# Attention stage of a graph network: first layernorm moved within the loop, y rows stored by 128 nodes, one-hot by one VectorE comparison

**Profiler page.** One profiled execution on the slowest core, in us unless ns is written; L12 is line 12 of the kernel. 1 busy time (PEld: TensorE's weight loads), 2 busy tenths in 40 slices (PEclk: granted clock), 3 DMA queues, 4 the chain that ended last, 5 costly groups with the idle time before them and its releaser, 6 DMA issues.

```text
span 2997.3 us, 69714 instructions
## 1 busy us (share of the span) xinstructions
PE 2841.4 (95%) x18353; PEld 2298.6 (77%) x18353; DVE 2168.0 (72%) x5137; ACT 1857.7 (62%) x4171; POOL 1825.3 (61%) x1901
## 2 busy tenths in 40 slices
PE   5759999999999998999999989999999899999998
PEld 4657777777777757888888878888888677777776
DVE  5238888888888855666666556666666699999998
ACT  2437877878888864555555545555555466666666
POOL 1047655555555107777777667777777677777772
PEclk9979999999999998999999999999999999999999
DMA  8975655555555427888888768888887688888885
GB/s 263 373 236 156 177 157 161 165 162 167 159 163 164 118 79 208 235 239 234 237 235 236 215 205 238 236 236 236 236 236 223 194 220 221 221 219 218 219 218 151
DMA packets 552626, 619.54 MB, mean 207 GB/s; under 512 B 70802, under 2 KB 445128, under 8 KB 552370
## 3 DMA queue, kind: packets, MB, share of 16 engines
q1 hardware_dynamic: 438808, 467.67, 51.8%
q0 software_dynamic: 61936, 124.72, 17.3%
q10 hardware_dynamic: 51744, 25.70, 2.9%
HBM read 411.58 MB, written 206.21 MB: 206 GB/s over the span
## 4 chain that ended last, share of the span: by engine, by line
PE 34%; POOL 30%; issue 18%; DVE 6%; DMA 5%; ACT 5%; DVEq 1%; POOLq 1%; SPq 1%; ACTq 0%
POOL rows_b L1384 29%; DMA hs_table<-hs_out 4%; PE bank L985 3%; PE bank L1004 3%; PE bank L996 3%; PE bank L1014 3%; PE bank L1010 3%; PE bank L990 3%; PE bank L986 3%; PE bank L1492 2%; PE bank L1500 2%; PE bank L1484 2%; PE bank L1507 2%; PE bank L1509 2%; DVE fstats L1609 2%
## 5 line engine op out<-in xcount | busy, mean ns | idle before, releaser
L1384 POOL DMA_INDIRECT rows_b<-y_table,idx_b x1416 | 1347.1, 951 | 604.7 <-issue 414.8
L967 POOL DMA_INDIRECT frows_b<-hs_table,fidx_b x472 | 468.6, 993 | 473.8 <-DVE fpre_b L1162 229.6
L1626 DVE TENSOR_TENSOR pre_b<-bank,rows_b 128x512 f32<-128x512 f32 x354 | 243.6, 688 | 239.8 <-issue 159.8
L1484 PE MATMUL bank<-psi_dst_s,xt_b 128*128 128x128 f32 x2832 | 381.7, 279 | 26.2 <-DMA xt_b<-xT 12.7
L1492 PE MATMUL bank<-z_b,to_slot 128*128 128x128 f32 x2832 | 384.3, 279 | 4.1 <-DVE pre_b L1626 2.9
L1500 PE MATMUL bank<-to_node,m_b 128*128 128x128 f32 x2832 | 375.8, 276 | 3.7 <-ACT m_b L1562 2.7
L1550 ACT COPY agg_b<-bank 128x424 f32<-128x424 f32 x354 | 182.3, 515 | 312.0 <-PE bank L1500 290.2
L1484 PEld LDWEIGHTS bank<-psi_dst_s,xt_b 128*128 128x128 f32 x2832 | 350.9, 195 | 29.1 <-issue 24.0
L1554 ACT ACTIVATE bank<-bank,phi_b_col 128x424 f32<-128x424 f32 x354 | 208.2, 588 | 258.7 <-PE bank L1509 258.6
L1492 PEld LDWEIGHTS bank<-z_b,to_slot 128*128 128x128 f32 x2832 | 346.8, 193 | 11.7 <-issue 9.3
L1640 DVE TENSOR_TENSOR xnew_b<-bank,xt_b 128x424 f32<-128x424 f32 x354 | 208.1, 588 | 199.5 <-ACT bank L1554 198.6
(11 more groups left out here) (162 smaller groups left out, 4993.3 us busy)
## 6 DMA issues: line engine op xcount, KB each, us to landing
dl_b<-dloc_d SPq DMA_DIRECT2D x354, 256.0 KB
xt_b<-xT SPq DMA_DIRECT2D x354, 212.0 KB
xT<-xnew_b SPq DMA_DIRECT2D x236, 212.0 KB
y_table<-yrow_b SPq DMA_DIRECT2D x236, 192.0 KB
fdl_b<-dloc_d SPq DMA_DIRECT2D x118, 256.0 KB, 3.4
xt_in<-in_xT SPq DMA_DIRECT2D x98, 256.0 KB, 4.9
hs_table<-hs_out ACTq DMA_DIRECT2D x98, 256.0 KB, 6.8
fx_b<-in_xT SPq DMA_DIRECT2D x118, 212.0 KB, 3.0
```

Source lines behind the costliest of these rows:

```text
L967: nc.gpsimd.indirect_dma_start(frows_b[:, i.slot(AHEAD), k, :], None, hs_table, bass.IndirectOffsetOnAxis(ap=fidx_b[:, i.slot(AHEAD), k:k ...
L1384: nc.gpsimd.indirect_dma_start(rows_b[:, i.slot(UNROLL), k, :], None, table, bass.IndirectOffsetOnAxis(ap=idx_b[:, i.slot(UNROLL), k:k + 1 ...
L1484: last = nc.tensor.matmul(wide[0][:, b * D:(b + 1) * D], xt_b[:, i.slot(UNROLL), FROM[b]:FROM[b] + WIN], psi_dst_s[:, l, :], start=True, s ...
L1626: v.tensor_tensor(pre_b[:, j.slot(2), :], wide[1][:, 0:K * D], rows_b[:, j.slot(UNROLL), :, :].rearrange("p k d -> p (k d)"), ALU.add).the ...
```

**Timings so far.**

- time, median of 3 runs: 3000.14 us (2999.92 to 3000.48)
- the profiled execution: its time, its span: 2999.06 us, 2997.3 us
- TensorE (PE) busy over the span: 2841.4 us, 95%
- VectorE (DVE) busy: 2168.0 us, 72%
- ScalarE (ACT) busy: 1857.7 us, 62%
- GpSimd (POOL) busy: 1825.3 us, 61%
- mean granted TensorE clock: 0.982

**Computes.**

```python
# Layer 0: graph attention, 8 heads of 16, over 50000 edges (src, dst), dst sorted, 50000 nodes x 128
h_src, h_dst = x @ W_src, x @ W_dst                          # per head
e = leaky_relu(h_src[src] + h_dst[dst], 0.2)
s = einsum('ehd,hd->eh', e, attn)
alpha = exp(s - segment_max(s, dst)[dst]) / (segment_sum(exp(...), dst)[dst] + 1e-8)
out = segment_sum(h_src[src] * alpha, dst) @ W_out + b_out + x
out = layernorm(out) * gamma + beta                          # "first layernorm"
x1 = layernorm(x + out)                                      # "second layernorm"

# Layers 1 to 3: message passing, residual
inv_deg = 1 / max(degree(dst), 1)
for l in range(3):
    m = relu(concat(x[dst], x[src]) @ psi_w[l] + psi_b[l])
    agg = segment_sum(m, dst) * inv_deg
    x = relu(concat(x, agg) @ phi_w[l] + phi_b[l]) + x
out = layernorm(x1 + x @ dp_w + dp_b)
```

**Modification.**

- TensorE, ScalarE and VectorE each do their part of the first layernorm (batch i-11) earlier in the iteration: the averaging matmul ahead of hd and u, ln and exp ahead of the copy of hd, norm1 and sum1 ahead of fpre and fleaky.
- The spreading one-hot `fslot_b` is made by one comparison on VectorE at the head of its iteration; the two ScalarE activations, the scratch tile `near_b` and the semaphore between them go.
- The y matmuls take 128 nodes at a time instead of 106. `x1T_b` becomes a ring of 16 batches without gaps, so that a group of 128 nodes may span two batches; a batch then does the groups that its nodes complete (three or four), 391 in all where there were 472. They are stored by one DMA per batch where there were two.

```diff
--- before.py
+++ after.py
@@ -874,7 +874,6 @@
         frows_b = sb("frows_b", [SLOTS, AHEAD, K, D])
         fmask_b = sb("fmask_b", [LANES, 2, 4, SLOTS])
         fhd_b = sb("fhd_b", [WIN, 2, BS])
-        near_b = sb("near_b", [WIN, BS])
         fslot_b = sb("fslot_b", [WIN, 2, BS])
         fnode_b = sb("fnode_b", [SLOTS, 2, K, WIN])
         fpre_b = sb("fpre_b", [SLOTS, K * D])
@@ -900,8 +899,8 @@
         rs2_b = sb("rs2_b", [D, BN])
         norm1_b = sb("norm1_b", [D, BN])
         sum1_b = sb("sum1_b", [D, BN])
-        x1T_b = sb("x1T_b", [D, 4, BN])
-        fy_b = sb("fy_b", [CP, 4, CT, D])
+        x1T_b = sb("x1T_b", [D, AHEAD * BN])
+        fy_b = sb("fy_b", [SLOTS, 4, CT, D])
 
         hd_p, row_p, agg_p, c1_p, c2_p, var1_p, var2_p, turn_p = bank
         out_p = hd_p
@@ -920,8 +919,16 @@
         q_scored, q_ran_max, q_seg_max, q_shift, q_exp, q_ran_sum, q_seg_sum, q_turned, q_denom, q_inv, q_alpha = [sem("q_" + s) for s in (
             "scored", "ran_max", "seg_max", "shift", "exp", "ran_sum", "seg_sum", "turned", "denom", "inv", "alpha")]
 
-        def node_rows(table, i):
-            return table[bass.ds(i.n(0, BN), BN), :].rearrange("(c p) d -> p c d", p=CP)
+        def x1_cols(i):
+            return x1T_b[:, i.slot(AHEAD) * BN:(i.slot(AHEAD) + 1) * BN]
+
+        def chunks(i):
+            whole = (i.off + 1) * BN // SLOTS - i.off * BN // SLOTS
+            return whole + 1 if i.fixed and i.n() == BATCHES - 1 and BATCHES * BN % SLOTS else whole
+
+        def chunk_rows(table, i):
+            first = i.turn * (AHEAD * BN) + i.off * BN // SLOTS * SLOTS
+            return table[bass.ds(first, chunks(i) * SLOTS), :].rearrange("(c p) d -> p c d", p=SLOTS)
 
         def attend_sync(sp):
             def body(i):
@@ -946,15 +953,14 @@
                 b, d = i.back(16), i.back(18)
                 if b.live():
                     sp.wait_ge(h_x1, b.n(1))
-                    sp.dma_start(xT_l[0][:, bass.ds(b.n(0, BN), BN)], x1T_b[:, b.slot(4), :]).then_inc(h_x1_out[b.slot(4)], 16)
+                    sp.dma_start(xT_l[0][:, bass.ds(b.n(0, BN), BN)], x1_cols(b)).then_inc(h_x1_out[b.slot(4)], 16)
                 if d.live():
                     sp.wait_ge(h_yev, d.n(1))
-                    for lo, hi in PARTS:
-                        sp.dma_start(node_rows(y_table[0], d)[lo:hi, :, :], fy_b[lo:hi, d.slot(4), :, :]).then_inc(h_rows_out[d.slot(4)], 16)
+                    sp.dma_start(chunk_rows(y_table[0], d), fy_b[:, d.slot(4), 0:chunks(d), :]).then_inc(h_rows_out[d.slot(4)], 16)
             walk(sp, body, BATCHES, 18, reach=4, unroll=AHEAD)
             for s in range(4):
-                for o, stores in ((h_x1_out, 1), (h_rows_out, len(PARTS))):
-                    sp.wait_ge(o[s], 16 * stores * len(range(s, BATCHES, 4)))
+                for o in (h_x1_out, h_rows_out):
+                    sp.wait_ge(o[s], 16 * len(range(s, BATCHES, 4)))
 
         def attend_gpsimd(pool):
             def body(i):
@@ -988,6 +994,10 @@
                     pe.wait_ge(h_s2, b.n(1))
                     wait(pe, h_x1, b.n())
                     nc.tensor.matmul(c2_p[:, 0:BN], centre[:], sum1_b[:], start=True, stop=True).then_inc(h_c2, 1)
+                if a.live():
+                    pe.wait_ge(h_sq1, a.n(1))
+                    wait(pe, h_ln1, a.n())
+                    nc.tensor.matmul(var1_p[:, 0:BN], average[:], sq1_b[:], start=True, stop=True).then_inc(h_v1, 1)
                 if i.live():
                     pe.wait_ge(h_x_in[i.slot(8)], i.use(8, 1) * 16)
                     wait(pe, h_hdev, i.n())
@@ -1004,10 +1014,6 @@
                         last = nc.tensor.matmul(u_p[:, k * D:(k + 1) * D], fslot_b[:, j.slot(2), k * SLOTS:(k + 1) * SLOTS],
                                                 fhd_b[:, j.slot(2), k * D:(k + 1) * D], start=True, stop=True)
                     last.then_inc(h_u, 1)
-                if a.live():
-                    pe.wait_ge(h_sq1, a.n(1))
-                    wait(pe, h_ln1, a.n())
-                    nc.tensor.matmul(var1_p[:, 0:BN], average[:], sq1_b[:], start=True, stop=True).then_inc(h_v1, 1)
                 if b.live():
                     pe.wait_ge(h_sq2, b.n(1))
                     wait(pe, h_ln2, b.n())
@@ -1026,8 +1032,10 @@
                         pe.wait_ge(h_yev, c.n())
                     apart(pe)
                     wait(pe, h_hdev, c.n(14) if not c.fixed or c.n(14) < BATCHES else BATCHES)
-                    for t in range(CT):
-                        last = nc.tensor.matmul(out_p[0:CP, t * D:(t + 1) * D], x1T_b[:, c.slot(4), t * CP:(t + 1) * CP],
+                    for t in range(chunks(c)):
+                        lo = (c.off * BN // SLOTS + t) * SLOTS % (AHEAD * BN)
+                        size = min(SLOTS, BATCHES * BN - c.n(0, BN) // SLOTS * SLOTS - t * SLOTS) if c.fixed else SLOTS
+                        last = nc.tensor.matmul(out_p[0:size, t * D:(t + 1) * D], x1T_b[:, lo:lo + size],
                                                 psi_src_s[:, 0, :], start=True, stop=True)
                     last.then_inc(h_y, 1)
                 if scored.opens(Q):
@@ -1044,17 +1052,12 @@
                 shifts, summed = i.back(6), i.back(8)
                 if d.live():
                     act.wait_ge(h_y, d.n(1))
-                    wait(act, h_rows_out[d.slot(4)], d.use(4) * 16 * len(PARTS))
-                    nc.scalar.copy(fy_b[:, d.slot(4), :, :].rearrange("p c d -> p (c d)"), out_p[0:CP, :]).then_inc(h_yev, 1)
+                    wait(act, h_rows_out[d.slot(4)], d.use(4) * 16)
+                    nc.scalar.copy(fy_b[:, d.slot(4), 0:chunks(d), :].rearrange("p c d -> p (c d)"), out_p[:, 0:chunks(d) * D]).then_inc(h_yev, 1)
                 if summed.opens(Q):
                     act.wait_ge(q_turned, summed.use(Q, 1))
                     wait(act, q_inv, summed.use(Q))
                     nc.scalar.activation(denom[:], turn_p[:, 256:384], ACT.Identity, bias=tiny_col[:, 0:1]).then_inc(q_denom, 1)
-                if i.live():
-                    act.wait_ge(h_dl_in[i.slot(4)], i.use(4, 1) * 16)
-                    wait(act, h_slot, i.n())
-                    nc.scalar.activation(near_b[:], fdl_b[:, i.slot(4), :], ACT.Square, bias=iota_col[:, 0:1],
-                                         scale=-1.0).then_inc(h_near, 1)
                 if a.live():
                     act.wait_ge(h_c1, a.n(1))
                     wait(act, h_v1, a.n())
@@ -1063,25 +1066,22 @@
                     act.wait_ge(h_c2, b.n(1))
                     wait(act, h_v2, b.n())
                     nc.scalar.activation(sq2_b[:], c2_p[:, 0:BN], ACT.Square, bias=bias_c[:, 2:3]).then_inc(h_sq2, 1)
+                if a.live():
+                    act.wait_ge(h_v1, a.n(1))
+                    wait(act, h_r1, a.n())
+                    nc.scalar.activation(ln1_b[:], var1_p[:, 0:BN], ACT.Ln, bias=eps_col[:, 0:1]).then_inc(h_ln1, 1)
+                if a.live():
+                    act.wait_ge(h_ln1, a.n(1))
+                    wait(act, h_n1, a.n())
+                    nc.scalar.activation(rs1_b[:], ln1_b[:], ACT.Exp, scale=-0.5).then_inc(h_r1, 1)
                 if i.live():
                     act.wait_ge(h_hd, i.n(1))
                     wait(act, h_u, i.n(-1))
                     nc.scalar.copy(fhd_b[:, i.slot(2), :], hd_p[:, 0:BS]).then_inc(h_hdev, 1)
-                    act.wait_ge(h_near, i.n(1))
-                    nc.scalar.activation(fslot_b[:, i.slot(2), :], near_b[:], ACT.Relu, bias=one_col[:, 0:1],
-                                         scale=-1.0).then_inc(h_slot, 1)
-                if a.live():
-                    act.wait_ge(h_v1, a.n(1))
-                    wait(act, h_r1, a.n())
-                    nc.scalar.activation(ln1_b[:], var1_p[:, 0:BN], ACT.Ln, bias=eps_col[:, 0:1]).then_inc(h_ln1, 1)
                 if b.live():
                     act.wait_ge(h_v2, b.n(1))
                     wait(act, h_r2, b.n())
                     nc.scalar.activation(ln2_b[:], var2_p[:, 0:BN], ACT.Ln, bias=eps_col[:, 0:1]).then_inc(h_ln2, 1)
-                if a.live():
-                    act.wait_ge(h_ln1, a.n(1))
-                    wait(act, h_n1, a.n())
-                    nc.scalar.activation(rs1_b[:], ln1_b[:], ACT.Exp, scale=-0.5).then_inc(h_r1, 1)
                 if b.live():
                     act.wait_ge(h_ln2, b.n(1))
                     wait(act, h_x1, b.n())
@@ -1103,6 +1103,10 @@
             def body(i):
                 j, p, m, a, b = i.back(1), i.back(2), i.back(9), i.back(11), i.back(12)
                 maxes, sums, summed = i.back(6), i.back(7), i.back(8)
+                if i.live():
+                    dve.wait_ge(h_dl_in[i.slot(4)], i.use(4, 1) * 16)
+                    wait(dve, h_u, i.n(-1))
+                    v.tensor_scalar(fslot_b[:, i.slot(2), :], fdl_b[:, i.slot(4), :], iota_col[:, 0:1], None, ALU.is_equal).then_inc(h_slot, 1)
                 if m.live():
```

(18 more changed lines are left out.)

**After the run.** Run time went down by 1.1%.

| | before | after |
|---|---|---|
| time, median | 3000.3 us (5 runs, 2999.92 to 3001.47) | 2969.03 us (5 runs, 2966.83 to 2969.24) |
| ratio | 1 | 0.9893, 95% interval 0.9882 to 0.9904 |
| span of the profiled execution | 2997.3 us | 2967.4 us |

The account below looks back on a forecast made before the run. TensorE, 97% busy, was taken to set the pace, waiting once per 7.6 us batch for the first layernorm's ring. Net -0.1 us over 118 batches (-12 us) and -6 us in the drain: 3000 - 18 = 2982 us, range 2963 to 2997.

Parts of the forecast that it names:

- the ring of the first layernorm: Attention stage: TensorE waits for norm1 once per batch; moving it ahead saves 0.2 us plus 0.08 for the restart.
- the wider y rows: TensorE's y matmuls: 391 instead of 472 by using 128 nodes, -0.13 us a batch after some overlap of the records.
- a new stand of TensorE before the averaging: TensorE waits for the square once averaging follows just behind the second centring: costs 0.2 to 0.3 us every batch.
- the drain: Batches after the last gathers, 6.0 us each: the other layernorm's ln leaves the ring, -0.5 us over some 13, -6 us.
- The sum over the steady batches: Attention stage: savings less the new TensorE wait, net -0.1 us a batch over 118 batches, -12 us.
- the wait of 0.2 us: TensorE's average wait per batch at the ring's end, before centring; transposes of three batches in four fill part of it.
- ScalarE's 1.4 us a batch: Work taken off ScalarE in each batch, 1.4 us, claimed to be work that nobody waited for.
- The strongest other side: VectorE, without slack, waits in order for exp: adds 0.15 us a batch, about 3015 us; slower overall given 0.10.

**Why the prediction was right, and what it missed.**

**What it said.** TensorE waits at the end of each batch for the ring of the first layernorm (centring, square, averaging, ln, exp, norm1, and the centring of the next batch); moving it ahead saves 0.28 us a batch, the wider y rows 0.13, a new stand of TensorE before the averaging takes 0.2 to 0.3 back; 12 us from the batches, 6 us from the drain; 2982 us, with 2963 to 2997 as the range. Measured: 2969 us, 31 us faster than before. Direction and range held; the gain was 1.7 times the forecast, and it is the width of the range, not the sum, that covers it.

**The main cause.** Before, the first layernorm's ring set the pace at 7.52 us a batch, and less work in a steady batch could not show until it was moved. Storing y by 128 nodes alone left the batch at 7.52 us and the time at 3002.3 us; the one-hot on VectorE alone left it at 7.52 us and the time at 2999.5. Moving the layernorm alone took the steady batch to 7.46 us but lengthened the loop's turns, and the time stayed at 2999.3. Only together do they pay: layernorm and one-hot 2982.0 us, all three 2969.0. Added in that order the parts are worth 1, 17 and 13 us; alone they are worth nothing that can be measured. The layernorm with the y rows and without the one-hot was not measured, so the order of the last two is one of two possible ones. Of the whole, 17 us come from the steady batches, 9 from the turns of the loop, 6 from the last 16 batches and 2.5 from the first five, less 4 us outside of them.

**The ring (right, but for the way it takes).** That TensorE waited for norm1 and not for ScalarE's copy, which the profile names as releaser, was read from the 0.15 us between norm1's end and the next centring. With y alone the saved matmuls turned into a wait before that same centring, which still started 0.15 us after norm1. The square, though, was not part of what set the pace: before, the averaging started 1.68 us after the square's end, directly behind hd and u in TensorE's order. The ring was long because it went through hd and u and, on ScalarE, through the other layernorm's ln; moving the block took these out, and norm1 now ends 2.2 us before it is needed, as forecast ("some 2 us").

**The new stand before the averaging (right).** Put at 0.2 to 0.3 us, it measures 0.27 us in the trace after: 0.16 us of waiting, with a hand-over of 0.06 us where 0.15 was assumed, and 0.11 us more for the averaging itself, which was not in the sum. Putting the averaging behind the hd matmuls took the stand away (2963.7 us), but the batch then fell only from 7.32 to 7.24 us, because another ring binds there, from the second centring over averaging, exp and norm1 to x1T.

**The sum over the steady batches (undersized).** The forecast wrote -0.1 us a batch, of a batch that it took for 7.6 us and that measures 7.52; the trace shows -0.20 (7.51 to 7.32). The terms as listed, -0.28 - 0.13 + 0.2 to 0.3, give -0.11 to -0.21, and the weaker end was carried on. The wait for the ring was also larger than the 0.28 us put down: moving the layernorm alone changed the batch by -0.06 us with the stand of 0.27 us in it, so it was worth 0.33 us. The step that was too small is the wait of 0.2 us: before, the centring starts 1.21 us behind the start of the y matmuls in the steady batches, with the layernorm moved 0.87, 0.98 or 1.09 us, 0.26 us less on average. The forecast had the transposes fill part of the wait in three batches of four; the trace has them in two of four. The y rows were worth 0.14 us (7.46 to 7.32), as forecast.

**The turns (the step that was missed).** The sum had no term for them. The loops are written out for 16 batches, and at a turn an engine branches back to the start of its loop. Before, ScalarE stood 1.8 to 2.3 us there and 0.9 to 1.2 us more ahead of the square, with nothing that it waited for in the profile. With the averaging moved directly behind the centrings, a late square stops TensorE at once: with the layernorm alone TensorE stood 3.0 to 4.1 us at four of the five turns, and the ten turn batches went from 86.6 to 95.4 us, which cancelled the gain elsewhere. Taking the one-hot off ScalarE as well brought them to 78.3 us, and all three parts to 78.0. The forecast said of that part only that nobody waited for ScalarE's 1.4 us a batch, which is true of the steady batch and false at the turns. That the stand comes with the length of the loop's code was shown by adding 128 semaphore increments per turn of ScalarE's loop to the changed kernel: ScalarE stood 2.6 to 2.7 us at each of its turns again, and instruction packets rose from 80 to 101. The turn batches took only 3.4 us more by it, so what the other part of the 17 us comes from (the activation ahead of the square, and the second stand behind it) is argued and not shown.

**The drain (right in size).** Forecast -6 us over some 13 batches; the drain has 11, and they gave 4.9 us (the last 16 batches, five steady ones among them, took 97.9 instead of 103.9 us). Most of its batches went from 6.0 to between 5.4 and 5.7 us. In all but the last of them TensorE no longer waits ahead of the centring, but in most norm1 ends only 0.2 to 0.5 us before it. With the layernorm moved alone, and with the layernorm and the one-hot, the same 11 batches gave 3.8 us, so about 1 us of the 4.9 is that of the y rows.

**The strongest other side (did not happen).** VectorE as the next limit, at 3015 us (0.15 us on 118 batches would be 3018), was wrong for this kernel: 90% busy, it still waits 0.2 to 1.1 us in nearly every steady batch for exp ahead of norm1. Its place in the order was near to binding all the same: with the averaging behind hd, a ring that ends in VectorE's x1T set the pace at 7.24 us, though VectorE still had idle time in each batch.

**What to carry to other kernels.**

Look for a matmul that starts a fixed small time after the same other engine's instruction in every batch: if the batch length is constant to 0.01 us while the work per batch varies, a ring sets the pace, and savings off it are worth nothing until it is moved. Follow the ring from start to start in the timeline: what an engine does in its order between two members is part of it, and a member that has long ended before the next one starts is not. After moving it, other parts get their worth, so parts must be priced in order and not one by one. Price the turns of a loop separately from its steady batches: what stands directly behind the branch on one engine decides how much of its restart the others see.

**What was not expected of the hardware.**

- VectorE stood 2.3 to 2.6 us at each of its turns in the changed kernel too (9.8 us over four turns), and its late x1T cost TensorE 0.93 us each time, as at this one. That is 3.7 us of the 4.8 that remain at the turns: the ten batches take 78.0 us where ten steady ones would take 73.2.

```profile
743.54 0.49 DVE L1109 TENSOR_SCALAR fslot_b<-fdl_b,iota_col 128x512 f32<-128x512 f32 x1 [2.51 <-issue]
...
750.81 0.95 PE L996 MATMUL bank<-sum_b,centre 128*128 128x424 f32 x2 [0.93 <-DVE x1T_b L1183]
```
